# First x in four DMAs, low parts of q's and k's weights on GpSimd, the last task's heads and all later stacks turned by TensorE

**Trace summary.** How to read it: one execution, slowest core, us unless ns; L and a number is a source line. 1 busy time by engine, 2 the same in 40 slices (tenths; PEclk the granted TensorE clock), 3 DMA queues, 4 the chain that set the end, 5 groups by cost and what they waited for, 6 DMA issues and landing times.

```text
span 358.6 us, 7094 instructions; the slowest of 8 cores (355.1 to 358.6 us)
## 1 busy us (share of the span) xinstructions
PE 326.6 (91%) x2747; PEld 193.8 (54%) x2747; DVE 288.7 (81%) x640; ACT 230.7 (64%) x422; POOL 40.9 (11%) x61
## 2 busy tenths in 40 slices
PE   6398999999999999999999999999999699395995
PEld 2388885654454454434544454345455356295985
DVE  2969967999999999999999999975965934535673
ACT  6584435810568878888898888888655476431380
POOL 5000000000022112000100020011560112101000
PEclk9679999999999999999999999999999899978998
DMA  6959999996100000000001014002742000000101
GB/s 149 208 96 113 132 132 136 128 126 144 38 5 5 31 32 24 12 32 3 3 2 32 2 32 130 3 3 64 192 138 81 3 0 12 21 0 3 58 0 58
DMA packets 18097, 21.36 MB, mean 60 GB/s; under 512 B 5748, under 2 KB 11732, under 8 KB 17904
## 3 DMA queue, kind: packets, MB, share of 16 engines
q1 hardware_dynamic: 17992, 20.89, 29.9%
q10 hardware_dynamic: 72, 0.03, 0.0%
HBM read 10.44 MB, written 3.06 MB: 38 GB/s over the span
## 4 chain that ended last, share of the span: by engine, by line
PE 66%; DVE 18%; DMA 7%; issue 4%; ACT 2%; SPq 1%; POOL 0%; POOLq 0%; DVEq 0%; ACTq 0%
PE ps_acc L1584 21%; PE ps_s L1557 16%; PE ps_m L1541 9%; DVE sums_masked L1332 5%; DMA qs<-q_marks_scr 4%; PE ps_acc L1862 2%; DMA x<-in_x 2%; PE ps_acc L405 2%; PE ps_s L231 1%; PE ps_s L232 1%; PE ps_s L233 1%; DVE maxes L1325 1%; PE ps_m L1616 1%; PE ps_s L1511 1%; PE ps_m L1613 1%
## 5 line engine op out<-in xcount | busy, mean ns | idle before, releaser
L1249 ACT ACTIVATE probs<-ps_s 128x512 f32<-128x512 f32 x288 | 155.8, 596 | 49.8 <-PE ps_s L1557 46.0
L1325 DVE TENSOR_REDUCE maxes<-ps_m 128x2 f32<-128x1024 f32 x80 | 96.7, 1220 | 4.0 <-PE ps_m L1541 3.5
L1584 PE MATMUL ps_acc<-probs,vs 128*32 128x256 f32 (+1 forms) x1280 | 92.1, 370 | 1.3 <-ACT acc_sb L1284 0.9
L1557 PE MATMUL ps_s<-qs,ks 58*128 58x512 f32 (+3 forms) x384 | 75.8, 413 | 0.0
L1332 DVE CUSTOM_DVE_ANT_0 sums_masked<-ps_m,window 128x512 f32<-128x512 f32 (+1 forms) x128 | 73.3, 620 | 2.2 <-PE ps_m L1541 0.4
L1541 PE MATMUL ps_m<-ks,qs 56*128 56x512 f32 (+3 forms) x416 | 65.0, 354 | 2.9 <-DVE maxes L1332 1.2
L1557 PEld LDWEIGHTS ps_s<-qs,ks 58*128 58x128 f32 x384 | 35.7, 185 | 52.3 <-ACT probs L1249 45.2
L1584 PEld LDWEIGHTS ps_acc<-probs,vs 128*32 128x32 f32 x1280 | 26.8, 108 | 37.8 <-issue 23.5
L1215 POOL TENSOR_SCALAR_AFFINE_SELECT probs<-probs 128x512 f32<-128x512 f32 x32 | 19.9, 635 | 234.8 <-ACT probs L1249 234.8
L1541 PEld LDWEIGHTS ps_m<-ks,qs 56*128 56x128 f32 x416 | 36.9, 186 | 15.8 <-DVE maxes L1332 6.3
L405 PE MATMUL ps_acc<-w_o 128*128 128x512 f32 x52 | 20.7, 461 | 0.0
(11 more groups left out here) (149 smaller groups left out, 414.2 us busy)
## 6 DMA issues: line engine op xcount, KB each, us to landing
ks<-parts SPq DMA_DIRECT2D x36, 128.0 KB, 13.6
qs<-parts SPq DMA_DIRECT2D x18, 128.0 KB, 10.3
x<-in_x SPq DMA_DIRECT2D x4, 512.0 KB, 9.8
o_scr<-acc_sb SPq DMA_DIRECT2D x7, 256.0 KB, 2.3
ks<-k_marks_scr SPq DMA_DIRECT2D x4, 320.0 KB
latent<-in_L_ffn_w_fc SPq DMA_DIRECT2D x1, 1024.0 KB, 5.4
mx<-in_x SPq DMA_DIRECT2D x2, 512.0 KB, 8.2
latent<-in_L_ffn_w_proj SPq DMA_DIRECT2D x1, 1024.0 KB, 4.7
```

Of the source, the lines that this page charges most:

```text
L1249: act.activation(probs[:, s % RING, bank], ps_s[:, use % BANKS], ACT.Exp).then_inc(ring_taken, 1)
L1325: last = dve.tensor_reduce(most[:, :, p, t, spot], ps_m[:, 2 * slot:2 * slot + 2], AX.X, ALU.max)
L1557: last = pe.matmul(ps_s[:, place, col:col + width], stacks.k[rows, stacks.at(u, p), j * P:(j + 1) * P], stacks.q[c][rows, stacks.at(u, p), ...
L1584: last = pe.matmul(ps_acc[h * VW:(h + 1) * VW, q0 + a - col:q0 + b - col], vs[:, j, GH * u + h], probs[:, s % RING, h, a:b], start=(s in T ...
```

**Old kernel.**

| | us |
|---|---|
| median of 3 runs (lowest to highest) | 361.59 (360.04 to 361.98) |
| the profiled execution: its own time | 360.31 |
| its span (slowest core, core 7) | 358.6 |
| spans of the 8 cores | 355.1 to 358.6 |

**Task.**

```python
x = x + attn(layernorm(x))       # qkv = x @ W_attn + b_attn; softmax of causal q k / 4; @ W_proj + b_proj
x = x + ffn(layernorm(x))
# ffn: h = x @ (tern(w_fc) * scale).T + gate * (x @ v.T @ fast_b.T @ u.T)
#      r = maximum(h, 0);  out = (r * r) @ (tern(w_proj) * scale).T
# tern(w) = clip(round(w / scale), -1, 1), scale = mean(abs(w), axis=1)
```

**Patch.** In the projections: x's first chunk comes in four DMAs with a semaphore each, W_attn in two (q and k, then v). GpSimd scales q's weights and makes the low parts of q's and k's, VectorE only v's. In the attention stage: the later stacks (the third and fourth group of heads, both chunks) are all turned by TensorE, 24 turns where there were 12, with one copy by ScalarE for each and a filler behind every second one; their marks are loaded after the turns of each chunk. The early stacks' second query marks get a semaphore of their own. In the table `AT` the ternary projection's bounds, the residual and norm of the first chunk and the second chunk's scaling move. In the MLP: the last task's heads are transposed by TensorE, inverted and scaled by VectorE and turned back by TensorE; three of eight squares go to GpSimd, none to ScalarE.

```diff
@@ -126,7 +126,7 @@
 OPENING = MAX_END[1] + 8
-TURNS = (1 + SHARERS) * GH
+TURNS_FIRST, TURNS = (1 + SHARERS) * GH, NCH * (1 + SHARERS) * GH
 SPOTS = 4
@@ -170,17 +170,19 @@
 ACC_OUT, INVERT, RECIP_OUT = 1, 6, 7
 AFTER = (("acc_out", ACC_OUT), ("invert", INVERT), ("recip_out", RECIP_OUT))
+W2_ORDER = (2, 3, 0, 1)
 LATE = maxes_by().index(NM + ROWS_BEHIND) + 1
 AT = {
     "load_weights": 2 * TASK_END[EARLY_END] + 1,
     "turn_low": LATE, "take_low": LATE, "fc_bounds": LATE, "low_factor": LATE + 3, "take_low_factor": LATE + 3,
     "fc_ternary": LATE + 3, **{("form_w1", n): LATE + 8 + n + n // KD * 2 for n in range(2 * KD)},
-    "load_proj": LATE + 9, "proj_bounds": LATE + 17, "proj_ternary": LATE + 17,
-    **{("form_w2", n): LATE + 21 + n for n in range(KH // 2)}, "turn_scales": LATE + 25,
-    "load_second": 2 * TASK_END[-2] + 11, "scale_second": 2 * NS + 1, "split_second": 2 * NS + 2,
+    "load_proj": LATE + 9, "proj_bounds": LATE + 16, "proj_ternary": LATE + 16,
+    **{("form_w2", n): LATE + 20 + n for n in range(KH // 2)}, "turn_scales": LATE + 24,
+    "load_second": 2 * TASK_END[-2] + 11, "scale_second": 2 * NS - 5, "split_second": 2 * NS + 1,
     "load_first": 2 * TASK_END[-2] + 1, "scale_first": 2 * TASK_END[-2] + 6, "split_first": 2 * TASK_END[-2] + 9,
-    **{("project", n): LATE + 15 + n for n in range(2)}, "vary_first": LATE + 16, "norm_first": LATE + 17,
+    **{("project", n): LATE + 15 + n for n in range(2)}, "vary_first": LATE + 18, "norm_first": LATE + 21,
     "turn_first": 2 * NS - 1, "take_first": 2 * NS - 1,
 }
...
@@ -209,6 +211,11 @@
 RING_USES = {event: i for i, event in enumerate(event for event in plan() if event[0] in ("bank", "rows", "turn"))}
+def turned_uses(c):
+    return RING_USES["turn", (TURNS_FIRST if c == 0 else TURNS) - 1] + 1
 def banks_taken(s):
     return RING_USES["bank", (s, GH - 1)] + 1
...
@@ -459,7 +437,7 @@
     ps_o = lead.ps_m[:, i]
-    pe.wait_ge(lead.o_split, KD * (n + 1))
+    pe.wait_ge(lead.o_split, KD * (n + 1) + n)
     if n > 0:
         pe.wait_ge(lead.x1_ready, 2 * (n - 1) + i + 1)
...
@@ -513,10 +491,13 @@
         self.chain = t.sem(f"norm_chain_{tag}")
         self.rooted = t.sem(f"rooted_{tag}")
-    def prepare(self, dve, x, n):
+    def prepare(self, dve, x, n, loaded):
         base = LN_LINKS * n
         for t in range(TT):
+            if loaded:
+                dve.wait_ge(loaded[t], 16)
             last = dve.bn_stats(self.stats[:, t], x[:, t])
         last.then_inc(self.chain, 1)
...
@@ -821,9 +802,10 @@
 TURN_AT = 3
-DVE_SQUARES = 6
-INVERTED, LOWERED, RESIDUAL = 1, 5, 7
-SPLIT, PROJECTED = 4, (5, 6)
+DVE_SQUARES, POOL_SQUARES = (0, 2, 4, 6, 7), (1, 3, 5)
+INVERTED, LOWERED, RESIDUAL = 3, 5, 7
+TURNED_LAST, TURNED_BACK = 1, 3
+SPLIT, PROJECTED = 3, (5, 6)
...
@@ -836,14 +818,16 @@
         xn_t = [t.sb(f"xn_t{i}", [P, 2, KD, CH], F32R, side="right") for i in range(2)]
         norm = Norm(t, "attn")
         w_qkv_in, w_o_in = sh.w_qkv_in, t.sb("w_o_in", [P, KD, DIM], side="right")
-        w_qkv_loaded, w_o_loaded = t.sem("w_qkv_in"), t.sem("w_o_in")
+        w_qk_loaded, w_v_loaded, w_o_loaded = t.sem("w_qk_in"), t.sem("w_v_in"), t.sem("w_o_in")
+        tile_in = [t.sem(f"tile_in{i}") for i in range(TT)]
         q_marks, k_marks = [t.sb(name, [P, NCH, TT, P], side="right") for name in ("q_marks", "k_marks")]
         unmarked = t.sb("unmarked", [P, P], side="right")
         marked = t.sem("marked")
         ones = t.sb("ones", [P, VW], side="right")
         warm, warm_set = t.sb("warm", [P, CH], BF16, side="right"), t.sem("warm_set")
         biases_in, masked, seen_in, seen_set = t.sem("biases_in"), sh.masked, t.sem("seen_in"), t.sem("seen_set")
-        weights_high, weights_split = t.sem("weights_high"), t.sem("weights_split")
+        weights_high, qk_split, v_split = t.sem("weights_high"), t.sem("qk_split"), t.sem("v_split")
+        q_scaled = t.sem("q_scaled")
         b_qk_in, ones_set = t.sem("b_qk_in"), t.sem("ones_set")
         parts, vs = sh.parts, sh.vs
         ps_t = t.ps("ps_t", [P, 2, 512])
...
@@ -862,8 +846,10 @@
         def sync(sp):
-            load(sp, 0)
-            sp.dma_start(w_qkv_in[:], io["W_attn"].rearrange("(k p) n -> p k n", p=P)).then_inc(w_qkv_loaded, 16)
+            for t in range(TT):
+                sp.dma_start(x[0][:, t], x_dram[0][:, t]).then_inc(tile_in[t], 16)
+            for loaded, cols in ((w_qk_loaded, slice(0, 2 * DIM)), (w_v_loaded, slice(2 * DIM, 3 * DIM))):
+                sp.dma_start(w_qkv_in[:, :, cols], io["W_attn"].rearrange("(k p) n -> p k n", p=P)[:, :, cols]).then_inc(loaded, 16)
             sp.dma_start(keep["seen"][:], io["seen"].partition_broadcast(P)).then_inc(seen_in, 16)
             for m in range(2 * KD):
                 bias = io["b_attn"][m * P:(m + 1) * P].rearrange("(y x) -> x y", y=GH)
...
@@ -891,7 +877,7 @@
                     load_stacks(sp, sh, stack_load)
             sp.wait_ge(xn_ready, NKC)
-            load_q_marks(sp, scr, sh.early, 1, sh.early_marks)
+            load_q_marks(sp, scr, sh.early, 1, sh.second_marks)
             for stack_load in BY_CHUNK[SHARERS]:
                 load_stacks(sp, sh, stack_load)
...
@@ -917,6 +903,19 @@
             pool.affine_select(out=unmarked[:], in_=unmarked[:], compare_op=ALU.is_ge, fill=0.0, base=-MARKS,
                                pattern=[[0, P]], channel_multiplier=1).then_inc(marked, 1)
+            pool.wait_ge(w_qk_loaded, 16)
+            pool.tensor_scalar(w_qkv_in[:, :, 0:DIM], w_qkv_in[:, :, 0:DIM], SCALE, None, ALU.mult).then_inc(q_scaled, 1)
+            pool.wait_ge(q_scaled, 1)
+            for part, tiles in ((1, range(KD, 2 * KD)), (2, range(KD))):
+                pool.wait_ge(weights_high, part)
+                for m in tiles:
+                    cols = slice(m * P, (m + 1) * P)
+                    last = pool.tensor_tensor(by_row(w_qkv[:, 1, :, cols]), by_pair(w_qkv_in[:, :, cols]),
+                                              by_row(w_qkv[:, 0, :, cols]).bitcast(F32), ALU.subtract)
+            last.then_inc(qk_split, 1)
             pool.wait_ge(seen_in, 16)
             pool.wait_ge(marked, 2)
...
@@ -945,21 +945,11 @@
             dve.wait_ge(b_qk_in, 16 * 2 * KD)
             dve.tensor_scalar(keep["b_qk"][:, 0:KD], keep["b_qk"][:, 0:KD], SCALE, None, ALU.mult)
-            dve.wait_ge(weights_high, 1)
-            for m in range(KD):
-                for k in range(KD):
-                    cols = slice(m * P, (m + 1) * P)
-                    dve.scalar_tensor_tensor(by_row(w_qkv[:, 1, k, cols]), by_pair(w_qkv_in[:, k, cols]), SCALE,
-                                             by_row(w_qkv[:, 0, k, cols]).bitcast(F32), ALU.mult, ALU.subtract)
-            dve.wait_ge(weights_high, 2)
-            for m in range(KD, 2 * KD):
-                cols = slice(m * P, (m + 1) * P)
-                dve.tensor_tensor(by_row(w_qkv[:, 1, :, cols]), by_pair(w_qkv_in[:, :, cols]),
-                                  by_row(w_qkv[:, 0, :, cols]).bitcast(F32), ALU.subtract)
+            copy_low(dve, xn_t[0], ps_t, xt_copied, xt_split, 0)
+            dve.wait_ge(weights_high, 3)
             dve.tensor_tensor(w_qkv[:, 1, :, 2 * DIM:], w_qkv_in[:, :, 2 * DIM:], w_qkv[:, 0, :, 2 * DIM:].bitcast(F32),
-                              ALU.subtract).then_inc(weights_split, 1)
-            copy_low(dve, xn_t[0], ps_t, xt_copied, xt_split, 0)
+                              ALU.subtract).then_inc(v_split, 1)
             normalise(1, 1)
             def body(n, used, u, left):
...
@@ -1015,16 +1007,19 @@
             set_values(0, KT // 2)
             norm.take_root(act, 0)
-            act.wait_ge(w_qkv_loaded, 16)
-            for m in range(KD):
-                cols = slice(m * P, (m + 1) * P)
-                last = act.activation(by_row(w_qkv[:, 0, :, cols]), by_pair(w_qkv_in[:, :, cols]), ACT.Copy, scale=SCALE)
-            last.then_inc(weights_high, 1)
-            for m in range(KD, 2 * KD):
-                cols = slice(m * P, (m + 1) * P)
-                act.copy(by_row(w_qkv[:, 0, :, cols]), by_pair(w_qkv_in[:, :, cols]))
+            act.wait_ge(w_qk_loaded, 16)
+            for tiles in (range(KD, 2 * KD), range(KD)):
+                if 0 in tiles:
+                    act.wait_ge(q_scaled, 1)
+                for m in tiles:
+                    cols = slice(m * P, (m + 1) * P)
+                    last = act.copy(by_row(w_qkv[:, 0, :, cols]), by_pair(w_qkv_in[:, :, cols]))
+                last.then_inc(weights_high, 1)
+            copy_high(act, xn_t[0], ps_t, xt_ready, xt_copied, 0)
+            act.wait_ge(w_v_loaded, 16)
             act.copy(w_qkv[:, 0, :, 2 * DIM:], w_qkv_in[:, :, 2 * DIM:]).then_inc(weights_high, 1)
-            copy_high(act, xn_t[0], ps_t, xt_ready, xt_copied, 0)
             act.wait_ge(marked, 2)
...
@@ -1080,7 +1075,7 @@
                 pe.wait_ge(xt_split, KD * (n + 1))
                 if n == 0:
```

(160 more changed lines are left out.)

2 lines of the change are left out of this document (1 added, 1 removed).

**Forecast.** The prediction took waits that the change touches to set the end of three stretches; gains of 1.8 + 1.0 + 3.3 + 5.6 + 0.3 = 12.0 us gave 349.6 us, between 345.5 and 355.5.

**After the run.** Change in run time: -2.9%.

| | us |
|---|---|
| ratio to the kernel before (95% interval) | 0.9707 (0.9671 to 0.9743), so 351.0 for 361.59 |
| all 20 executions after: median (lowest to highest) | 368.39 (350.37 to 384.73) |
| all 20 executions before: median (lowest to highest) | 362.29 (359.74 to 373.3) |
| the profiled execution after: its own time; span of core 4 | 363.86; 346.9 |

The ratio compares undisturbed executions, three of the 20 after: in the others some cores show a lower granted clock than the rest, and the slowest core sets the time, which is why the median of all lies above the ratio's 351.0 and even above that of the kernel before.

The account below looks back on a forecast made before the run.

Parts of the forecast that it names:

- the late weights: Last task: TensorE's 3.57 us wait for the ternary projection, made after two residuals, should go; 3.3 us gained.
- the start: Before the first score maximum: projections about 1.4 us earlier, maxima no longer waiting for second query marks; 1.8 us gained.
- the turns: First twelve maxima with their turns: with half the fillers VectorE paces them, about 1.26 us each instead of 1.34; 1.0 us gained.
- the last heads: MLP start: 5.68 us wait and 2.4 us of half clock go, less 1.0 us turning and 1.5 us waiting; net 5.6 us.
- The last square off ScalarE: Very end of the kernel: the last square leaves ScalarE; 0.3 us gained.
- The strongest way to a slower time: Late key marks stall TensorE 6 us, GpSimd's weights 3 us late, its squares cost 8 us: 366.6 us; slower, chance 0.03.

Follow-up runs that it names:

- late weights alone: Kernel before with only the late weights' new order (projection's bounds one place earlier, both residuals behind the ternary projection, form_w2 reordered); ratio 0.9816 to the kernel before.
- late weights and last heads: Kernel before with the late weights' new order and the last heads turned on chip, projections, marks and turned stacks unchanged; 351.21 us median, ratio 0.9691.

**Why the time came out near the forecast, and which steps missed.**

The forecast was 349.6 us (345.5 to 355.5); the ratio gives 351.0. Direction and size held, but the terms did not: the late weights were sized too small, the start, the turns and the last heads too large, and that the errors nearly cancelled is luck. The main cause of the measured gain is that TensorE no longer stands, and no longer runs at a lower clock afterwards, at two places where it waited: at the ternary projection during the last task, and at the last task's heads in the MLP. With these two parts alone the kernel took 0.9691 (0.9635 to 0.9747) of the time before, with the whole change 0.9707.

- **Start, forecast 1.8 us: nothing.** That the projections begin earlier was right, by 1.2 us in the mean of the cores where 1.4 was forecast, and so was taking the second query marks out of the wait. The failing step is that the remaining waits, fillers and stacks, would let the maxima start earlier too. The first maximum's mean over 8 cores is 53.3 us after and 53.0 before. The forecast read the wait for the marks on core 7 before, the one core that had it; on the others TensorE's own work led to the first maximum. After, five cores stand for a key stack, up to 3.62 us; on core 4 it landed 17.59 us after its issue, from a queue that moves 131 to 144 GB/s between 44 and 56 us. The Trainium skill, "DMA: Bandwidth & Descriptors", section "Issuing engines are not separate DMA queues", says that DMAs of the scalar, sync and GpSimd engines all run on the same 16 DMA engines and interleave. The trace shows these 16 engines full, at a share of 1.02 to 1.14 between 44 and 56 us; as SyncE issues all the large loads there, it does not test another issuer. Holding back 320 KB of marks that nobody needed yet took the wait away on every core and brought the first maximum to 52.0 us in the mean.
- **The clock at the first maxima, not in the forecast: 9 to 12 us lost on three cores.** Cores 0, 2 and 7 ran at half clock behind their wait for the key stack and took 44.8 to 47.0 us from the first maximum to the first score instead of 35.5. Core 5 lost the clock elsewhere, in the last task (63.2 us from the last maximum to the last value); why is open.
- **Turns with half the fillers, forecast 1.0 us over the first twelve maxima: 0.7 us there, 0.3 us by the first score.** The thirteenth maximum starts 15.5 us after the first on core 4 after and 16.2 us on core 7 before. The step assumed that a dropped filler frees its 0.43 us. In the chain of core 4 after, a turn with no filler ahead of it takes 0.78 to 0.80 us and one with a filler 0.46 or 0.47, so a pair of maxima with their turns shrinks by about 0.1 us only. From the thirteenth maximum to the first score the time grows from 19.6 to 20.0 us: the twelve turns that the change adds run there, and the forecast put them at nothing. Why the turn takes longer without a filler was not tried.

```profile
55.49 0.43 PE ps_m L1545 x4
55.92 0.78 PE ps_s L1512 x2
56.70 0.43 PE ps_m L1545 x4
57.14 0.44 PE ps_acc L383
57.57 0.46 PE ps_s L1512 x2
```

- **Late weights, forecast 3.3 us: 5.2 us on core 7's figures (60.7 to 55.5), 7.1 us on core 0's.** The mechanism held: TensorE's wait of 3.57 us for the ternary projection is gone once VectorE makes it ahead of the two residuals. The mis-sized term is the clock: behind the wait the granted clock of core 7 was 0.61 between 284 and 288 us, that is 3.1 us at half speed and 1.6 us lost, and 3.57 + 1.6 is the 5.2 us measured. Core 0 had the same wait and then 0.73, 0.50 and 0.91 over the 12 us from 280 us on, 3.4 us lost, and 3.57 + 3.4 is 7.0 us. The forecast counted the clock at the last heads and forgot it here. With the new order of the late weights alone the kernel took 0.9816 (0.9755 to 0.9876) of the time before. The Trainium skill, "TensorE: Matmul & The Clock Gate", section "Loop structure matters more than you think", says that matmuls behind a long wait for DMA run at TensorE's lower clock. The trace shows the same at both places, with 0.61 behind the wait for VectorE here and 0.65 at the last heads.
- **Last heads, forecast 5.6 us: 2.3 to 3.9 us.** The wait of 5.68 us and the half clock behind it did go. Both terms set against them were too small: turning forth and back takes 0.36 + 1.01 = 1.4 us from start to next start, not 1.0, and the waits for VectorE are 1.28 + 1.38 = 2.7 us, not 1.5. That is 1.6 us more, which leaves 4.0 of the 5.6 us; on core 7's figures (22.8 to 18.9 us) 3.9 us were gained. On other cores before, the stretch was shorter (21.2 us at least), and so was the gain.
- **The last square off ScalarE, forecast 0.3 us:** the last stretch is 32.6 to 32.8 us on cores 1, 3, 4 and 6 after, and 32.5 to 33.8 before; a gain of its own cannot be read from that.
- **The strongest way to a slower time** (late marks stalling TensorE, GpSimd late with the weights, its squares holding the MLP) did not come: on the cores that kept their clock nothing was lost from first maximum to last maximum (35.5 and 147.0 us), GpSimd ended the low parts at 13.45 us, and its squares took 1.04 us where 1.26 had been taken from another product. Where time was lost, it was to the clock, on cores 0, 2 and 7 at the first maxima and on core 5 in the last task.

**What to carry to other kernels.**

A wait of TensorE is priced with the lower clock behind it: here 3.57 us of standing cost 5.2 us on one core and 7.1 us on another, and a new order of VectorE's work on the way returned all of it. Before an early stage is sped up, ask on every core what the next one waits for last: one core waited for a transfer, the others for TensorE, and with a full DMA queue there most of the earlier finish only became a wait. Bytes that are not needed yet, queued ahead, are then the thing to move. When several terms make a sum, a total that fits does not show that the terms do; the starts of each kind of instruction, core by core, do.

**What the runs showed of the hardware.**

How long the lower clock lasted was not expected. In the profiled execution of the change, cores 0, 2 and 7 stood 2.06, 3.62 and 1.79 us for the key stack and then ran the opening at half clock; cores 1, 3, 4, 5 and 6, which waited between nothing and 1.42 us, did not in the opening. On core 2 the first maximum:

```profile
55.73 0.80 PE L1545 MATMUL ps_m<-ks,qs 56*128 56x512 f32 x2 [3.62 <-DMA ks<-parts]
```

and its TensorE by stretches of 2 us (busy us, instructions, clock, DMA share, GB/s):

```profile
52.00:54.00 2.00, 0.12 (x1) 1.00 1.10 135
54.00:56.00 2.00, 0.27 (x2) 0.56 1.07 131
56.00:58.00 2.00, 2.00 (x6) 0.50 1.08 139
...
70.00:72.00 2.00, 2.00 (x8) 0.50 0.45 65
...
82.00:84.00 2.00, 2.00 (x10) 0.50 0.44 90
```

The clock stayed at 0.50 (1.2 GHz) for over 27 us with TensorE shown busy throughout, and the stretch from first maximum to first score took 47.0 us where 35.5 is usual. On cores 0 and 7 it took 46.4 and 44.8 us. With 320 KB of the early key marks sent later, where the stacks came sooner and the fillers beside the turns were as few, no core waited there or lost the clock in the opening, and four executions took 349.12 to 351.89 us. That points to the wait, not to the fewer fillers, as what starts it. The fewer fillers may still be what makes it last: with the opening as before and all its fillers, one core stood 2.69 us and took 37.2 us from first maximum to first score where 35.8 is usual (late weights alone), and another stood 2.02 us and took 35.8 (late weights and last heads). This is not shown, as no run changed the fillers alone; nor was more work in the wait tried.
